# Latent attention on one core: half a weighing in every unit, sums and outputs between score products

## What was changed

TensorE does one half of a weighing in every unit, behind the second pair of score products, in place of two halves in every even unit. `sums` and `output` move from the end of their units to a place behind the third pair. ScalarE's `keep_out` moves from between the third and fourth exponentials of unit 1 to behind the fourth.

```diff
@@ act step @@
                     if exists(n):
-                        exponentials(n, b, g, u, (2,))
+                        exponentials(n, b, g, u, (2, 3))
                     if u == 1 and group(it - 1):
                         keep_out(it - 1)
-                    if exists(n):
-                        exponentials(n, b, g, u, (3,))
@@ pe step @@
-                    last = (it, u - 2) if u >= 2 else (it - 1, u + 2)
+                    half = u % 2
+                    last = (it, 0) if u >= 2 else (it - 1, 2)
                     for c in range(TB):
                         if exists(n):
                             scores_by_keys(n, g, u, c)
                         if exists(n + 2):
                             scores(n + 2, *ahead, c)
-                        if u % 2 == 0 and c % 2 == 1 and exists(n - 2):
-                            weigh(n - 2, *last, c // 2)
+                        if c == 1 and exists(n - 2 - half):
+                            weigh(n - 2 - half, *last, half)
+                        if c == 2 and u == 2 and group(it - 1):
+                            sums(it - 1)
+                        if c == 2 and u == 1 and group(it - 2):
+                            output(*((b, g - 2) if g >= 2 else (b - 1, g + 2)))
                         if c == 0 and exists(n + 1):
                             turn_maxima(n + 1, (u + 1) % HG)
-                    if u == 2 and group(it - 1):
-                        sums(it - 1)
-                    if u == 1 and group(it - 2):
-                        output(*((b, g - 2) if g >= 2 else (b - 1, g + 2)))
```

## The computation

```python
q = (x @ Wq + bq).reshape(B, S, H, Dh)
latent = x @ Wl + bl
k = (latent @ Wk + bk).reshape(B, S, H, Dh)
v = (latent @ Wv + bv).reshape(B, S, H, Dh)
scores = jnp.einsum('bihd,bjhd->bhij', q, k) * SCALE
attn = jax.nn.softmax(scores, axis=-1)
out = jnp.einsum('bhij,bjhd->bihd', attn, v).reshape(B, S, D)
out = out @ Wo + bo
```

## The kernel as it stood

| | |
|---|---|
| median of 3 runs | 3335.2 us (3331.54 to 3335.5) |
| profiled execution, its time | 3330.7 us |
| its span | 3329.0 us |
| TensorE busy over the span | 2756.3 us, 83% |
| VectorE busy | 2585.6 us, 78% |
| ScalarE busy | 2044.0 us, 61% |
| latent attention, first to last product by keys | 2330.8 to 3035.5 us |

### Its profile

One profiled execution on the slowest core, in us unless ns is written; L12 is line 12 of the kernel. 1 busy time (PEld: TensorE's weight loads), 2 busy tenths in 40 slices (PEclk: granted clock), 3 DMA queues, 4 the chain that ended last, 5 costly groups with the idle time before them and its releaser, 6 DMA issues. The chain is left out here.

```text
span 3329.0 us, 50341 instructions
## 1 busy us (share of the span) xinstructions
PE 2756.3 (83%) x13411; PEld 1640.6 (49%) x13412; DVE 2585.6 (78%) x3168; ACT 2044.0 (61%) x4073; POOL 1461.7 (44%) x1329
## 2 busy tenths in 40 slices
PE   4688888888888888888888669945999999998998
PEld 3354544454544545454545456632444444445984
DVE  5899999999999999999999535666566656664546
ACT  2588888888888888888888624413555555553321
POOL 2455555555555555555555300442222222221176
PEclk9899899989899999999998789957999999999999
DMA  6000000000000000000000031243011101111552
GB/s 244 18 25 23 23 23 24 24 24 24 24 24 24 24 24 24 24 24 24 24 24 23 14 111 49 78 116 110 25 32 30 30 27 32 30 28 52 157 163 69
DMA packets 195749, 156.93 MB, mean 47 GB/s; under 512 B 27484, under 2 KB 169554, under 8 KB 194258
## 3 DMA queue, kind: packets, MB, share of 16 engines
q1 hardware_dynamic: 183378, 130.78, 12.7%
q0 software_dynamic: 12288, 25.19, 2.7%
HBM read 80.37 MB, written 58.72 MB: 42 GB/s over the span
## 5 line engine op out<-in xcount | busy, mean ns | idle before, releaser
L1153 DVE COPY_PREDICATED cw_table_ps<-cw_masks,cw_table_ps 128x1024 f32<-128x1024 int16 (+5 forms) x384 | 540.7, 1408 | 51.3 <-DVE cw_table_ps L1153 1.7
L1353 PE MATMUL cw_scores_ps<-cw_kT,cw_qT 128*128 128x512 f32 x1024 | 553.3, 668 | 24.6 <-ACT cw_kT L1220 16.9
L1779 DVE TENSOR_REDUCE la_neg_max<-la_scores_ps 128x1 f32<-128x512 f32 x512 | 339.1, 679 | 271.1 <-PE la_scores_ps L1858 268.8
L1822 ACT ACTIVATE la_probsT<-la_turned_ps 128x512 f32<-128x512 f32 x512 | 294.4, 598 | 325.8 <-PE la_turned_ps L1875 324.2
L1372 PE MATMUL cw_turn_ps<-ident,cw_probs 128*128 128x128 f32 x2048 | 319.0, 306 | 180.8 <-ACT cw_probs L1280 113.3
L1234 ACT COPY cw_logits<-cw_scores_ps 128x1024 f32<-128x1024 f32 x256 | 258.9, 1011 | 294.2 <-PE cw_scores_ps L1353 294.2
L1372 PEld LDWEIGHTS cw_turn_ps<-ident,cw_probs 128*128 128x128 f32 x2048 | 254.7, 156 | 321.1 <-issue 161.7
L1280 ACT ACTIVATE cw_probs<-cw_logits,cw_neg_max 128x512 f32<-128x512 f32 x512 | 364.1, 727 | 12.4 <-DVE cw_neg_max L1160 9.2
L1060 POOL CAST cw_shift_f<-cw_shift 128x1280 bf16<-128x1280 int16 x64 | 80.0, 1250 | 588.8 <-DVE cw_masks L1137 588.8
L1353 PEld LDWEIGHTS cw_scores_ps<-cw_kT,cw_qT 128*128 128x128 f32 x1024 | 200.3, 216 | 188.8 <-issue 154.3
L1160 DVE TENSOR_REDUCE cw_neg_max<-cw_logits 128x4 f32<-128x2048 f32 x128 | 290.4, 2269 | 0.0
(11 more groups left out here) (244 smaller groups left out, 5573.3 us busy)
## 6 DMA issues: line engine op xcount, KB each, us to landing
cw_x_batch<-xn_T SPq DMA_DIRECT2D x64, 256.0 KB, 2.4
expert_x<-attn_out SPq DMA_DIRECT2D x6, 2048.0 KB, 30.3
ex_x_in<-expert_x SPq DMA_DIRECT2D x48, 256.0 KB, 3.2
expert_y<-ex_y_out SPq DMA_DIRECT2D x48, 256.0 KB, 2.2
cw_wout<-Wout_dram SPq DMA_DIRECT2D x256, 32.0 KB
la_k_parts<-latent_k SPq DMA_DIRECT2D x96, 64.0 KB
la_q_parts<-latent_q SPq DMA_DIRECT2D x384, 16.0 KB
expert_x<-attn_out SPq DMA_DIRECT2D x5, 1024.0 KB, 10.6
```

The source lines that it names most:

```text
L1153: dve.copy_predicated(rows[:, :, far + 1:H1][:, :, ::-1], masks[:, i, :, far + 1:H1][:, :, ::-1], rows[:, :, 1:H1 - far][:, :, ::-1]).then ...
L1353: op = pe.matmul(scores_ps[:, h, :], qT[:, k, b * P:(b + 1) * P], kT[:, h], start=True, stop=True)
L1779: dve.tensor_reduce(neg_max[:, s, b:b + 1], scores_ps[:, b % 2, :], AX.X, ALU.max, negate=True).then_inc(max_done, 1)
L1822: act.activation(probsT[:, u, c, :], turned_ps[:, c % 2, :], ACT.Exp).then_inc(exp_done, 1)
```

## Forecast, written ahead of the run

TensorE was taken to set the pace, with waits for VectorE and exponentials, at 22.2 us a round. Saving 2 x 1.07, less 0.65 and 0.4, left 1.1 us x 32 = 35 us: 3300 us, 8 in 10 between 3274 and 3325.

## Measured

The edit saved 0.67% of the run time.

The kernel with the change takes 3311.98 us (median of 4 runs, 3310.99 to 3312.64) against 3335.24 us before; the ratio is 0.9933, with a 95% interval of 0.9915 to 0.995. It is 23 us faster. The profiled execution has a span of 3309.8 us.

A forecast was written before the change was run, and what follows sets the result against it.

The forecast's parts named there:

- That leaves 1.1 us x 32 = 35 us: Latent attention, 32 rounds: 2 x 1.07 us saved, 0.65 given back and 0.4 lost leave 1.1 us a round, 35 us.
- The place in unit 3 is free: Unit 3: TensorE has holes while VectorE alternates maxima and reciprocals, so one more half weighing fits, saving 1.07 us a round.
- Unit 0 gains a full half weighing, 1.07 us: Unit 0: moving its half weighing into unit 1 takes the full 1.07 us out of unit 0.
- Unit 1 pays 1.07 us less the 0.42 us that TensorE waits there, 0.65 us: Unit 1: the added half weighing partly fills TensorE's 0.42 us wait, so 0.65 us a round is given back.
- 0.4 us lost to a short wait at the end of unit 0 and to sums standing alone: Estimated 0.4 us a round lost: unit 0's end has no filler, and sums stand alone between score products.
- fewer holes may spare some of this: After the idle stretch a weighing takes 1.76 us at a fallen clock; fewer holes may save some, left to the range.
- The slower outcome: Remaining hole drops the clock every round through units 0 and 1: 1.8 us against 1.1 gained, 3357 us; chance slower 0.07.
- the copy of the output and the normalising have slack: Exponentials, output copy and normalising have slack, so their later places cost nothing.

## Looking back

### Why the prediction was right in time and wrong in cause

**Main cause of the measured gain: TensorE's clock.** The stage has 32 rounds of four units; a unit is one head of one batch. Before the turning of the maxima in unit 0, TensorE's weight load waits 1.2 us for VectorE's last maximum, and unit 3 ahead of it has smaller waits (0.3 to 0.7 us). Before the change, the granted clock fell at this hole in 13 of 29 rounds, and each fall made unit 0 about 1.5 us longer (one 2.9 us), 21.4 us together. With the change it stays at 1.00 from 2420 us on, and the stage is 21.4 us shorter (23 us in the medians). At full clock a round takes 21.25 us before and 21.26 after: the new order gains and loses 0.7 us a round, which cancel. The kernel before with nothing but three useless products a round in the hole, its order unchanged, took 3314.1 us, against 3312.0 of the change: the clock alone is enough for the gain. By the Trainium skill, page "TensorE: Matmul & The Clock Gate", Part 1, the clock's gate follows how busy the engine has been of late. That run agrees, since it changed nothing but how much TensorE did in the hole (granted clock 0.94 to 0.99 before, 1.00 with the hole filled).

**The direction and the time held, by luck**: 3300 us was forecast with 3274 to 3325, and 3312 came. The sum's 35 us were not there, and the clock, which stood outside the sum, gave 21 us.

**The step that failed: "That leaves 1.1 us x 32 = 35 us" for the new order.** It measured 0.0 us a round. The sum moved one half weighing from unit 2 into unit 3 and one from unit 0 into unit 1. Its terms, by the runs that did a part alone:

- The place in unit 3 is free (1.07 us saved): right in the main. With that half weighing alone moved there, unit 2 lost 1.18 us, unit 3 grew by 0.26, 0.92 us net, and the kernel took 3283.9 us.
- Unit 0 gains a full half weighing, 1.07 us: too much. It gained 0.67 us; the weighing at the end of the unit had been giving VectorE and ScalarE time for the last maximum and exponential, and without it TensorE's weight loads wait for them (0.41 and 0.42 us in the trace after).
- Unit 1 pays 1.07 us less the 0.42 us that TensorE waits there, 0.65 us: too little. It paid 0.86 us. The 0.42 us was the wait of a weight load. The rows below this list show the products around it: by its modelled end the first ran until 2601.78 us, and the next began at 2601.76, so the products themselves left hardly a gap to fill. That this is the whole of the difference is not shown.
- Together the two moves of weighing gain 0.72 us a round (21.25 to 20.53), not the 1.49 (2 x 1.07 - 0.65) of the forecast.
- 0.4 us lost to a short wait at the end of unit 0 and to sums standing alone: wrong in place and size. On top of the new weighing, moving sums, output and the copy of the output cost 0.73 us a round, half of it at the end of unit 1, where output had stood, and half at the end of unit 2, where sums had stood; there the weight load now waits 0.75 us for VectorE. With the weighing alone moved the kernel took 3286.6 us, so these moves gave back 25 us. Moved alone, with the weighing in its old place, they cost nothing (ratio 0.9998): half a weighing still stood at the end of unit 2, and in unit 1 about one wait for ScalarE a round went as one for VectorE came.

The products around the 0.42 us wait in unit 1, kernel before:

```profile
2601.38 0.40 PE L1858 MATMUL la_scores_ps<-la_k_parts,la_q_parts 96*128 96x512 f32 x1
...
2601.76 0.50 PE L1875 MATMUL la_turned_ps<-la_q_parts,la_k_parts 128*128 128x512 f32 x1
```

**What was left to the range was the result**: "fewer holes may spare some of this" was the whole gain. The slower outcome that it named, a clock that falls in every round because the hole before unit 0 stays, did not come: the wait of 1.22 us is still there, yet the clock holds. A fall cost about 1.5 us where there was one, not far from the 1.8 us at which it was priced.

**Right as far as it was tried: the copy of the output and the normalising have slack.** The later copy together with the moved sums and outputs, and the weighing in its old place, left the time unchanged. No run moved the copy alone.

### What to carry to other kernels

Before adding up what a new order saves, compare equal rounds of the trace at equal granted clock: an average round mixes the order with the falls of the clock, and here all of the difference was the second. An engine's work at the end of a unit may be what hides another engine's last result; moving it away opens a wait there, so moves that each look free must be tried one at a time (one move here gave 52 us, all together 23).

### What was not expected of the hardware

Work that nobody needs made the kernel faster: 96 superfluous products, 0.87 us for three, took 21.6 us off (3335.7 to 3314.1 us). A fall of the clock did not need long idleness: with a weight load's wait of 1.2 us (0.9 us between the products) behind a unit with smaller holes, it came in some rounds and not in others that look the same, and cost about 1.5 us each time. The wait by itself does not decide it, since one of the same length stands in the trace after the change without a fall. What tips it in one round and not in the next stays open; filling the hole in unit 0 with products, or unit 3 with half a weighing, was enough to end the falls.
